# Column-shifted tap tiles written by SBUF-to-SBUF transfers in place of VectorE copies

## The chip, the cores and the metric

One Trainium2 chip, 8 cores. Every core runs the same program on one of the eight images (48 channels, 64 x 64 pixels); no core talks to another. The metric is the device time in microseconds of the slowest core, the median over runs.

## What is computed

An image x passes through four residual steps, each on a group-normalised copy of x (16 groups of 3 channels):

```
x = x + conv0(gn(x))    # 1x1 conv to q,k,v; 3x3 depthwise; channel attention in 8 heads; 1x1 projection
x = x + conv1(gn(x))    # 1x1 conv to 288; 3x3 depthwise; q,k,v of 96; per 8x8 patch irfft2(rfft2(q)*rfft2(k));
x = x + conv2(gn(x))    #   layer norm over the 96 channels; v * that; 1x1 projection to 48
x = x + scan(gn(x))     # 5-tap convolutions carried down, up, right and left over the rows and columns
```

The change touches how the 3x3 convolutions of conv0, conv1 and conv2 get their inputs. A 1x1 convolution followed by a 3x3 depthwise one is computed as one 3x3 convolution: nine taps, each a matmul of shifted pixels with the product of the two weights.

## The kernel before

Work runs in four stages: attention (conv0, "phase 0" in the code), layer 1 and layer 2 (conv1 and conv2, phases 1 and 2), and the scan. The first three go over 8 slabs of 8 rows (512 pixels), each slab in 4 blocks of 128 pixels. The engines run programs of their own (one function per engine) and meet at semaphores.

The normalised x of a pair of slabs is xn (ScalarE, L929). It is split in two float32r parts, xh (xn rounded, L932) and xm (the rest, L1165 in `split_x`; for 16 of the partitions xm holds the whole value). A pair's xh and xm have two buffers; the partition half 0 to 63 holds the even slab of the pair, 64 to 127 the odd one, 10 rows of 64 columns each (8 and one above and below).

The matmuls read `taps`, a tile with 3 slots (one slab each, slot = slab mod 3) and, in each slot, 3 versions of the slab: shifted right by a column (dx = 0), as it is (dx = 1, "the centre") and shifted left (dx = 2). Rows 0 to 63 of the partitions hold xm, 64 to 95 xh, 96 to 127 xh once more. A second tile, `taps_c`, packs 16 channels for 3 column shifts and 2 row shifts into its partitions. In the attention stage the third version is packed differently: the partitions 96 to 127 of versions 0 and 1 hold the left-shifted xm and xh, and version 2 holds 32 channels at three row shifts.

How a slab o >= 1 gets into its slot before the change:

- SyncE (L407 on), whose queue issues the transfers in the order of the slabs, waits for the pair's xm (`parts`) and for the slot (`slot_free` in the attention stage; conv slab o - 3 done in the layers), and issues `move_centre` (L389): xm into partitions 0 to 63 of the centre, xh into 64 to 95, and in the layers xh into 96 to 127 too. In the attention stage it then issues three shifted transfers of 32 partitions (L428), in the layers the two row transfers of dx = 1 (`move_rows`, L398).
- VectorE, in `stage` (L1201), called at a fixed place of its own order two slabs ahead, waits for the centre to land and writes the shifted versions with copies: in the attention stage L1210 and L1211 (32 partitions, from xh and xm) and L1180 (96 partitions, from the centre); in the layers L1177 and L1178 (128 partitions). It then increments `staged`.
- In the layers SyncE waits for `staged` of slab o just before it starts slab o + 1 and issues the row transfers of dx = 0 and 2 out of the shifted versions.
- TensorE waits for `staged` before the slab's first matmul, and for the row transfers before the last pass or passes of a block.

Slab 0 is built by VectorE and ScalarE in two parts without the moves of the centre. Slab 1 of the layers is issued by GpSimd (L561 to L567) instead of SyncE; behind it in GpSimd's order stand the subtractions `low` (L520, qk_lo), which the spectrum matmuls of slab 0 wait for.

TensorE's order in a layer (L785) is: conv block 0 of slab o, the projection of slab o - 3, the spectrum of slab o - 1, conv blocks 1 and 2, the inverse of slab o - 1, the turn of slab o - 2, conv block 3 (slabs 1 and 2 have their first two blocks together). VectorE's `stage`, ScalarE's copies out of PSUM and GpSimd's work are woven into the same slabs. In the attention stage GpSimd also issues the weight loads of the later stages, each held back until a given count of conv blocks is done (L482 to L496).

Of the kernel before, what the change touches and what calls it, by code (L numbers as in the profile page):

```python
# [58 lines left out]
def build(nc, d):  # L59
    ctx = ExitStack()  # L60
    with ctx:
# [205 lines left out]
        def moves(phase, o):  # L267

            if phase and o == 1:
                return (0, 0)  # L270
            whole = (0, 0) if o == 0 else (2, 0) if phase == 0 else (3, 0)
            return (whole[0], 3 if phase == 0 else 6)

        def moved(phase, o):

            before = [moves(n // SLABS, n % SLABS) for n in range(phase * SLABS + o + 1) if n % SLABS % SLOTS == o % SLOTS]
            return 16 * sum(t for t, c in before), 16 * sum(c for t, c in before)

        def wait_centre_moved(eng, phase, o):
            if phase and o == 1:  # L280
                eng.wait_ge(second_centre, 16 * 3 * phase)
            else:
                wait(eng, t_ready[o % SLOTS], moved(phase, o)[0])
# [104 lines left out]

        def move_centre(eng, phase, o):  # L389

            k, e, h = o % SLOTS, (o // 2) % 2, HALF * (o % 2)
            done = second_centre if phase and o == 1 else t_ready[k]
            eng.dma_start(taps[0:HALF, k, 1].bitcast(F32), xm[h:h + HALF, e].bitcast(F32)).then_inc(done, 16)
            eng.dma_start(taps[HALF:HALF + WHOLE, k, 1].bitcast(F32), xh[h:h + WHOLE, e].bitcast(F32)).then_inc(done, 16)
            if phase:
                eng.dma_start(taps[HALF + WHOLE:128, k, 1].bitcast(F32), xh[h:h + WHOLE, e].bitcast(F32)).then_inc(done, 16)

        def move_rows(eng, phase, o, dx):  # L398

            k, e, h = o % SLOTS, (o // 2) % 2, HALF * (o % 2)  # L400
            done = second_rows if phase and o == 1 else c_ready[k]
            src = xm[h + WHOLE:h + C, e] if o and dx == 1 else taps[WHOLE:C, k, dx]
            for dy in range(2):
                at = PART * (3 * dy + dx)
                eng.dma_start(taps_c[at:at + PART, k, 0:STAGED - dy, :].bitcast(F32), src[:, dy:, :].bitcast(F32)).then_inc(done, 16)

        @block.sync  # L407
        def _(sp):
# [6 lines left out]
            for phase in range(3):  # L415
                for o in range(SLABS):
# [12 lines left out]
                    else:  # L429
                        if o == 0:  # L430
                            sp.wait_ge(centre, 2 * phase + 2)
                            move_rows(sp, phase, 0, 1)
                            sp.wait_ge(staged, phase * SLABS + 1)
                            move_rows(sp, phase, 0, 0)
                            move_rows(sp, phase, 0, 2)
                        if o >= 2:
                            if o > 2:
                                sp.wait_ge(staged, phase * SLABS + o)
                                move_rows(sp, phase, o - 1, 0)
                                move_rows(sp, phase, o - 1, 2)  # L440
# [4 lines left out]
                            move_rows(sp, phase, o, 1)  # L445
                        if o == SLABS - 1:
                            sp.wait_ge(staged, phase * SLABS + o + 1)
                            move_rows(sp, phase, o, 0)
                            move_rows(sp, phase, o, 2)
# [13 lines left out]
        def _(pool):  # L463
# [152 lines left out]
        def _(pe):  # L616
# [41 lines left out]
            for o in range(SLABS):  # L658
                if o:
                    pe.wait_ge(staged, o + 1)  # L660
# [34 lines left out]
            def first_conv(l):  # L695

                banks = [ps_qkv[0], ps_qkv[1], ps_f[0], ps_f[1]]
                for part in range(2):
                    for passes in ((1, 4, 7), (0, 3, 6, 2, 5, 8)):
# [5 lines left out]
                        else:  # L705
                            pe.wait_ge(staged, (l + 1) * SLABS + 1)
# [10 lines left out]
            def conv(l, o, k):  # L717
# [7 lines left out]
                if k == 0:  # L725
                    pe.wait_ge(staged, (l + 1) * SLABS + o + 1)
# [369 lines left out]
        def _(dve):  # L1096
# [104 lines left out]
            def stage(phase, o):  # L1201

                k, e, h = o % SLOTS, (o // 2) % 2, HALF * (o % 2)
                if phase == 0:
                    dve.wait_ge(parts, o // 2 + 1)
                    if o < SLOTS:
                        dve.wait_ge(pool_cleared, SLOTS)
                    else:
                        dve.wait_ge(slot_free, o - SLOTS + 1)
# [39 lines left out]
            stage(0, 1)  # L1249
            for o in range(SLABS):  # L1250
                for k in range(BLOCKS):
                    b = BLOCKS * o + k
                    fold(o, k)
                    if k == 2 and o + 2 < SLABS:
                        stage(0, o + 2)
# [134 lines left out]
            for l in range(2):  # L1390
# [6 lines left out]
                stage(l + 1, 1)  # L1397
                for o in range(SLABS):
# [24 lines left out]
                    if o == 1:  # L1423
                        stage(l + 1, 3)
# [212 lines left out]
```

## Time and profile before

| | |
|---|---|
| median of 3 runs | 454.88 us (453.31 to 458.52) |
| the profiled execution | 452.73 us; span from first to last instruction 450.9 us |
| attention stage | about 20 to 75 us |
| layer 1, layer 2 | about 94 to 193 us, 196 to 294 us |
| scan | 297 us to the end |
| busy share of the span | TensorE 83%, VectorE 66%, ScalarE 43%, GpSimd 43% |

In the rows further down PE is TensorE (PEld its weight loads), DVE VectorE, ACT ScalarE, POOL GpSimd, and SPq or POOLq the queue on which SyncE or GpSimd issues transfers. L731 is line 731 of the kernel. A row of a timeline gives the start and the length in microseconds, then line, operation, output <- input, the shape and the count; in brackets stands the idle time of that engine before it and what ended it. A row of the list of lines gives busy time in us and the mean ns of one instruction, then the idle time before it. A row of the stretches gives busy us and instruction count per engine, the granted TensorE clock as a share of full speed, the mean busy share of the 16 DMA engines, and GB/s.

### The profile page before, as it was taken

The page shows a single profiled execution, that of the slowest core. Times are in us where ns is not written, and L with a number is a line of the kernel's source. Part 1 is how long each engine was busy: PE and PEld are TensorE (multiplying, and loading weights), DVE is VectorE, ACT ScalarE, POOL GpSimd, SP SyncE. Part 2 cuts the span into 40 slices and gives each one's busy share as a digit, 9 for nine tenths or more (in the row PEclk, how much of TensorE's full clock was granted, in tenths as well). Part 3 has the DMA queues.
Part 4 walks back from the last instruction along what each step waited for, and adds up shares of the span by engine and source line. Part 5 has one row for each costly group of instructions (what it writes and reads, how often), then busy time and mean ns, then how long its engine had stood idle before and what let it go on. Part 6 is the DMA issues. An engine that isn't in the chain of part 4 may idle for free. (4 is left out here: it accounts for less than half of the span.)

```text
span 450.9 us, 14026 instructions; the slowest of 8 cores (447.8 to 450.9 us)
## 1 busy us (share of the span) xinstructions
PE 376.1 (83%) x5074; PEld 332.5 (74%) x5074; DVE 299.3 (66%) x1332; ACT 192.7 (43%) x612; POOL 195.0 (43%) x410
## 2 busy tenths in 40 slices
PE   0368896659899999648999999669999987999996
PEld 0358795259788988347889998259898866888885
DVE  5826896563667757962677757956777754777774
ACT  1522536245565565344565665258116771111110
POOL 4112100025566667204544455335555543555773
PEclk9996998569999999659999999558999995999998
DMA  6487830025122200006122200000000000000011
GB/s 168 140 169 164 247 69 0 0 41 137 41 66 51 57 8 2 0 15 138 41 65 52 61 3 1 1 3 3 5 4 4 5 3 4 4 4 6 21 30 30
DMA packets 16341, 21.01 MB, mean 47 GB/s; under 512 B 9584, under 2 KB 10624, under 8 KB 16240
## 3 DMA queue, kind: packets, MB, share of 16 engines
q1 hardware_dynamic: 13824, 12.38, 12.1%
q0 software_dynamic: 2016, 6.96, 6.5%
q8 instruction: 40, 0.66, 0.6%
q10 hardware_dynamic: 432, 0.78, 0.6%
q14 instruction: 29, 0.24, 0.2%
HBM read 7.72 MB, written 0.79 MB: 19 GB/s over the span
## 5 line engine op out<-in xcount | busy, mean ns | idle before, releaser
L817 PE MATMUL bank<-fronts,w_part 112*128 112x32 bf16 x2298 | 111.8, 182 | 8.6 <-DVE fronts L1488 4.7
L594 POOL TENSOR_TENSOR below<-fronts 112x64 f32<-112x64 f32 x260 | 75.6, 291 | 77.0 <-DVE fronts L1469 55.6
L817 PEld LDWEIGHTS bank<-fronts,w_part 112*128 112x128 bf16 x2298 | 88.6, 98 | 24.1 <-issue 3.3
L840 PE MATMUL bank<-fronts,w_part 112*128 112x64 bf16 (+1 forms) x1155 | 82.0, 199 | 0.0
L1469 DVE TENSOR_TENSOR fronts<-bank,below 112x32 f32<-112x32 f32 x514 | 73.4, 183 | 6.4 <-PE bank L817 3.1
L731 PE MATMUL bank<-w_conv,taps 128*128 128x288 f32 x504 | 77.2, 299 | 0.2
L731 PEld LDWEIGHTS bank<-w_conv,taps 128*128 128x128 f32 x504 | 70.4, 188 | 1.4 <-ACT v_ring L994 0.3
L840 PEld LDWEIGHTS bank<-fronts,w_part 112*128 112x128 bf16 x1155 | 54.0, 99 | 0.0
L520 POOL TENSOR_TENSOR qk_lo<-qk_now,qk_hi 128x384 fp32r<-128x384 f32 x30 | 31.9, 1067 | 47.9 <-ACT v_ring L994 42.2
L857 PE MATMUL bank<-fronts,one_part 112*128 112x128 bf16 (+3 forms) x195 | 44.1, 233 | 0.8 <-ACTq L1082 0.5
L992 ACT CAST qk_hi<-bank 128x192 fp32r<-128x192 f32 x64 | 21.1, 329 | 43.5 <-PE bank L738 32.9
L753 PE MATMUL bank<-qk_hi,dft 128*128 128x384 f32 (+1 forms) x144 | 38.2, 332 | 1.6 <-POOL qk_lo L520 1.2
L668 PE MATMUL bank<-w_att,taps 128*128 128x288 f32 x196 | 34.8, 322 | 0.0
L1313 DVE TENSOR_TENSOR xs<-xs,bank 128x384 f32<-128x384 f32 (+1 forms) x36 | 17.7, 509 | 24.6 <-PE bank L753 16.5
L1079 ACT COPY cols_in<-bank 48x32 f32<-48x32 f32 x128 | 26.8, 209 | 8.6 <-PE bank L857 5.5
L753 PEld LDWEIGHTS bank<-qk_hi,dft 128*128 128x128 f32 x144 | 25.7, 188 | 5.4 <-POOL qk_lo L520 4.5
L668 PEld LDWEIGHTS bank<-w_att,taps 128*128 128x128 f32 x196 | 29.3, 203 | 0.2 <-DMA taps<-xm 0.2
L738 PE MATMUL bank<-w_conv,taps_c 128*128 128x288 f32 x112 | 23.6, 298 | 1.2 <-DMA taps_c<-taps 1.2
L753 PE MATMUL bank<-qk_lo,dft 128*128 128x384 f32 (+1 forms) x72 | 23.4, 325 | 0.0
L629 PE MATMUL bank<-qk 128*112 128x112 f32 x64 | 13.2, 291 | 11.4 <-DVE v_pix L1245 11.4
L1010 ACT ACTIVATE z<-bank,ln_shift,ln_rstd 128x96 f32<-128x96 f32 x60 | 21.1, 433 | 2.4 <-DVE ln_shift L1344 2.3
L993 ACT COPY qk_now<-bank 128x192 f32<-128x192 f32 x64 | 21.9, 342 | 0.0
(193 smaller groups left out, 669.7 us busy)
## 6 DMA issues: line engine op xcount, KB each, us to landing
taps<-xm SPq DMA_DIRECT2D x19, 160.0 KB, 2.5
taps<-xh SPq DMA_DIRECT2D x31, 80.0 KB, 2.2
raw<-in_raw_small POOLq DMA_DIRECT2D x2, 720.0 KB, 6.1
raw<-in_taps POOLq DMA_DIRECT2D x2, 720.0 KB, 7.7
taps<-xm SPq DMA_DIRECT2D x21, 63.0 KB, 5.8
taps_c<-taps SPq DMA_DIRECT2D x30, 40.0 KB, 2.0
raw<-in_taps POOLq DMA_DIRECT2D x2, 576.0 KB, 7.8
taps_c<-taps SPq DMA_DIRECT2D x30, 36.0 KB, 2.0
```

The lines of the kernel that those rows point to most:

```text
L520: pool.tensor_tensor(qk_lo[:, at, :], qk_now[:, at, :], qk_hi[:, o % 2, at, :].bitcast(F32), ALU.subtract).then_inc(lo_ready, 1)
L594: pool.tensor_tensor(below[0:SPAN, s % BELOWS, at:, :], fronts[0:SPAN, s, at:2, 1:1 + U], upper(s, at, 2 - at)[:, :, 1:1 + U], ALU.subtrac ...
L668: mm = pe.matmul(ps_att[b % QKV_BANKS][:, 0:6 * C], att_pixels(p, o % SLOTS, k), flat(w_att[:, p]), start=(p == 0), stop=(p == ATT_PASSES ...
L731: pe.matmul(ps_qkv[b % 2][:, 0:3 * CQ], pass_pixels(p, o % SLOTS, b), w_conv[l][:, p, :], start=(p == 0), stop=False)
L738: mm = pe.matmul(ps_qkv[b % 2][:, 0:3 * CQ], pass_pixels(p, o % SLOTS, b), w_conv[l][:, p, :], start=False, stop=(p == PASSES - 1))
L753: mm = pe.matmul(spectrum_out(i, n), dft[:, part, f, :], v[:, :, c0:c0 + CQ], start=(t == 0), stop=(t == 2))
L817: mm = pe.matmul(out, w_part[part][0:SPAN, 3 * way + du, :], front[:, :, du:du + U], start=first and du == 0, stop=last and du == 2, skip_ ...
L840: pe.matmul(rest_out(m, part, len(piece)), w_part[order][0:SPAN, 3 * rest_way(run_, m, part) + du, :], front[:, :, du:du + U], start=order ...
L857: mm = pe.matmul(ps_sum[i % 2][:, 0:k * U].rearrange("p (n u) -> p n u", u=U), one_part[0:SPAN, :], upper(first + LAG * part, part, k, ste ...
L993: act.copy(qk_now[:, k, :], ps[:, 0:2 * CQ])
L1079: act.copy(cols_in[HALF * (r % 2):HALF * (r % 2) + C, pw:W:2, r // 2], src[HALF * pw:HALF * pw + C, n - first, :]).then_inc(turned, 1)
L1469: dve.tensor_tensor(fronts[0:SPAN, m, part, 1:1 + U], ps_lower[part][(m // GROUP_SLOTS) % 2][0:SPAN, U * (m % GROUP_SLOTS):U * (m % GROUP_ ...
```

## The change

From slab 1 on all three versions of a slab are written by transfers out of xm and xh. `move_centre` issues, for dx = 1, 0 and 2 in the layers, three transfers each, the shifted ones as 10 runs of 63 columns per partition; in the attention stage two transfers each for dx = 1 and 0, and two more that put xh and xm, shifted left, into partitions 96 to 127 (the fourth group). `move_rows` takes all its rows from xm, shifted the same way. `stage` is gone, and with it the copies L1177, L1178, L1180, L1210 and L1211 for slabs 1 to 7; slab 0 keeps its own. TensorE waits for the transfers of `move_centre` instead of `staged`. SyncE and GpSimd issue a slab's 15 transfers one behind the other, with no wait for `staged`. Where `stage` stood ahead of `mask_ones` (which writes a row of `taps_c`), VectorE now waits for the conv slab that frees the slot.

```diff
         def move_centre(eng, phase, o):
             k, e, h = o % SLOTS, (o // 2) % 2, HALF * (o % 2)
             done = second_centre if phase and o == 1 else t_ready[k]
-            eng.dma_start(taps[0:HALF, k, 1].bitcast(F32), xm[h:h + HALF, e].bitcast(F32)).then_inc(done, 16)
-            eng.dma_start(taps[HALF:HALF + WHOLE, k, 1].bitcast(F32), xh[h:h + WHOLE, e].bitcast(F32)).then_inc(done, 16)
-            if phase:
-                eng.dma_start(taps[HALF + WHOLE:128, k, 1].bitcast(F32), xh[h:h + WHOLE, e].bitcast(F32)).then_inc(done, 16)
+            for dx in (1, 0, 2) if phase else (1, 0):
+                to, of = columns(dx)
+                eng.dma_start(taps[0:HALF, k, dx, :, to].bitcast(F32), xm[h:h + HALF, e, :, of].bitcast(F32)).then_inc(done, 16)
+                eng.dma_start(taps[HALF:HALF + WHOLE, k, dx, :, to].bitcast(F32), xh[h:h + WHOLE, e, :, of].bitcast(F32)).then_inc(done, 16)
+                if phase:
+                    eng.dma_start(taps[HALF + WHOLE:128, k, dx, :, to].bitcast(F32), xh[h:h + WHOLE, e, :, of].bitcast(F32)).then_inc(done, 16)
+            if phase == 0:
+                to, of = columns(2)
+                for dx, src in ((1, xh), (0, xm)):
+                    eng.dma_start(taps[HALF + WHOLE:128, k, dx, :, to].bitcast(F32), src[h:h + WHOLE, e, :, of].bitcast(F32)).then_inc(done, 16)
 
         def move_rows(eng, phase, o, dx):
...
-            src = xm[h + WHOLE:h + C, e] if o and dx == 1 else taps[WHOLE:C, k, dx]
+            to, of = columns(dx) if o else (slice(0, W), slice(0, W))
+            src = xm[h + WHOLE:h + C, e] if o else taps[WHOLE:C, k, dx]
             for dy in range(2):
                 at = PART * (3 * dy + dx)
-                eng.dma_start(taps_c[at:at + PART, k, 0:STAGED - dy, :].bitcast(F32), src[:, dy:, :].bitcast(F32)).then_inc(done, 16)
+                eng.dma_start(taps_c[at:at + PART, k, 0:STAGED - dy, to].bitcast(F32), src[:, dy:, of].bitcast(F32)).then_inc(done, 16)
...
                         if o >= 2:
-                            if o > 2:
-                                sp.wait_ge(staged, phase * SLABS + o)
-                                move_rows(sp, phase, o - 1, 0)
-                                move_rows(sp, phase, o - 1, 2)
                             sp.wait_ge(parts, phase * PAIRS + o // 2 + 1)
                             if o >= SLOTS:
                                 sp.wait_ge(conv_done, BLOCKS * ((phase - 1) * SLABS + o - SLOTS + 1))
                             move_centre(sp, phase, o)
-                            move_rows(sp, phase, o, 1)
...
+                            for dx in (1, 0, 2):
+                                move_rows(sp, phase, o, dx)
...
                 pool.wait_ge(parts, (l + 1) * PAIRS + 1)
                 move_centre(pool, l + 1, 1)
-                move_rows(pool, l + 1, 1, 1)
-                pool.wait_ge(staged, (l + 1) * SLABS + 2)
-                move_rows(pool, l + 1, 1, 0)
-                move_rows(pool, l + 1, 1, 2)
+                for dx in (1, 0, 2):
+                    move_rows(pool, l + 1, 1, dx)
...
                 if o:
-                    pe.wait_ge(staged, o + 1)
+                    wait_centre_moved(pe, 0, o)
...
                 if k == 0:
-                    pe.wait_ge(staged, (l + 1) * SLABS + o + 1)
+                    wait_centre_moved(pe, l + 1, o)
...
-            def stage(phase, o):
-
-                k, e, h = o % SLOTS, (o // 2) % 2, HALF * (o % 2)
-                if phase == 0:
-                    dve.wait_ge(parts, o // 2 + 1)
...
-                    dve.tensor_copy(taps[HALF + WHOLE:128, k, 1, :, 0:W - 1], xh[h:h + WHOLE, e, :, 1:W])
-                    dve.tensor_copy(taps[HALF + WHOLE:128, k, 0, :, 0:W - 1], xm[h:h + WHOLE, e, :, 1:W])
-                wait_centre_moved(dve, phase, o)
-                shifted(phase, o)
...
-                    if o != 1 and o + 2 < SLABS:
-                        stage(l + 1, o + 2)
                     if o + 2 == SLABS - 1:
+                        dve.wait_ge(conv_done, BLOCKS * (l * SLABS + 5))
                         mask_ones(l + 1, SLABS - 1, STAGED - 1)
...
                     if o == 1:
-                        stage(l + 1, 3)
+                        dve.wait_ge(conv_done, BLOCKS * (l * SLABS + 1))
                         mask_ones(l + 1, 3, 0)
```

`columns(dx)` gives the columns written and read: (1 to 63, 0 to 62) for dx = 0, all for dx = 1, (0 to 62, 1 to 63) for dx = 2. What counts the transfers for the waits (`moved`, `wait_centre_moved`) is changed to the new numbers.

## Rows read from the trace of the kernel before

**Rows 1.** Stretches: 20 to 62 us, two of the attention stage, one of layer 1.

```profile
20.00:62.00 42.00, 33.68 (x218) 32.04 (x218) 27.73 (x79) 14.89 (x36) 6.23 (x11) 0.92 0.79 177
24.00:36.00 12.00, 5.96 (x40) 5.26 (x40) 3.58 (x16) 3.38 (x9) 2.15 (x4) 0.94 0.95 183
48.00:60.00 12.00, 10.17 (x75) 9.23 (x73) 10.20 (x26) 4.76 (x13) 1.06 (x2) 1.00 0.95 254
144.00:156.00 12.00, 12.00 (x82) 11.05 (x81) 9.39 (x24) 6.78 (x25) 8.45 (x9) 1.00 0.22 48
```

**Rows 2.** Timeline of TensorE in the attention stage.

```profile
35.43 0.72 PE L629 MATMUL bank<-qk 128*112 128x112 f32 x2 [5.47 <-DVE v_pix L1245]
35.83 2.03 PE L668 MATMUL bank<-w_att,taps 128*128 128x288 f32 x7
...
54.46 0.45 PE L629 MATMUL bank<-qk 128*112 128x112 f32 x2 [1.33 <-DVE v_pix L1245]
...
66.79 1.17 PE L668 MATMUL bank<-w_att,taps 128*128 128x288 f32 x7
```

**Rows 3.** VectorE's copies: one in the timeline, two groups of the list of lines.

```profile
34.61 0.48 DVE L1180 CAST taps<-taps 96x630 fp32r<-96x630 f32 x1 [6.92 <-DMA taps<-xh]
...
L1178 DVE CAST taps<-taps 128x630 fp32r<-128x630 f32 (+2 forms) x18 | 10.4, 577 | 0.0
...
L1180 DVE CAST taps<-taps 96x630 fp32r<-96x630 f32 (+2 forms) x9 | 4.0, 448 | 9.8 <-DMA taps<-xh 9.8
```

**Rows 4.** SyncE's issues of one line or tile (ns min/median/max, starts); landing of L428.

```profile
L428 SPq DMA_DIRECT2D taps<-xm x21: 610/618/1830, 23.7 to 59.0; - x21
...
DMA to landing us min/median/max: 2.1/5.4/9.7
...
L394 SPq DMA_DIRECT2D taps<-xh x7: 592/595/703, 23.0 to 57.0; - x7
```

**Rows 5.** Timeline of TensorE: layer 1, the last row layer 2.

```profile
105.90 2.63 PE L731 MATMUL bank<-w_conv,taps 128*128 128x288 f32 x18
108.37 0.79 PE L738 MATMUL bank<-w_conv,taps_c 128*128 128x288 f32 x4
...
129.23 0.44 PE L753 MATMUL bank<-qk_hi,dft 128*128 128x384 f32 x1 [0.47 <-POOL qk_lo L520]
...
139.56 0.44 PE L753 MATMUL bank<-qk_hi,dft 128*128 128x384 f32 x1 [0.30 <-POOL qk_lo L520]
...
210.89 0.80 PE L738 MATMUL bank<-w_conv,taps_c 128*128 128x288 f32 x4 [1.17 <-DMA taps_c<-taps]
```

**Rows 6.** Timeline of VectorE and of ScalarE in layer 1.

```profile
125.05 0.49 DVE L1177 CAST taps<-taps 128x630 fp32r<-128x630 f32 x1 [1.80 <-DMA taps<-xh]
...
127.24 0.30 ACT L1004 ACTIVATE ln_std<-ln_sum,eps 128x4 f32<-128x4 f32 x1 [1.96 <-DVE ln_sum L1337]
```

**Rows 7.** DMA queue, packets, MB, share of 16 engines: 20.2 to 22.3, 50 to 56 us.

```profile
q1 hardware_dynamic: 272, 0.06, 14.7%
...
q1 hardware_dynamic: 671, 0.29, 18.8%
```

**Rows 8.** GpSimd: slab 1's first issue (timeline, layers 1 and 2); lines.

```profile
99.94 0.54 POOL L393 DMA_DIRECT2D taps<-xm  x1 [4.56 <-DVE xm L1165]
...
201.86 0.59 POOL L393 DMA_DIRECT2D taps<-xm  x1 [15.82 <-DVE xm L1165]
...
L405 POOL DMA_DIRECT2D taps_c<-xm x4 | 2.0, 493 | 0.0
...
L396 POOL DMA_DIRECT2D taps<-xh x2 | 1.0, 498 | 0.0
...
L393 POOL DMA_DIRECT2D taps<-xm x2 | 1.1, 562 | 20.4 <-DVE xm L1165 20.4
...
L477 POOL DMA_DIRECT2D raw<-in_taps x4 | 2.1, 531 | 16.2 <-PE bank L652 12.7 <-PE bank L668 3.5
...
L520 POOL TENSOR_TENSOR qk_lo<-qk_now,qk_hi 128x384 fp32r<-128x384 f32 x30 | 31.9, 1067 | 47.9 <-ACT v_ring L994 42.2
```

More of the change, by code:

```diff
@@ L265, in att_pixels @@
             return tap_pixels(taps[:, slot, t], dy + 2 * k)
[L267 to L272, printed above, removed]
         def moved(phase, o):
-            before = [moves(n // SLABS, n % SLABS) for n in range(phase * SLABS + o + 1) if n % SLABS % SLOTS == o % SLOTS]
-            return 16 * sum(t for t, c in before), 16 * sum(c for t, c in before)
+            slot = [n for n in range(phase * SLABS + o + 1) if n % SLABS % SLOTS == o % SLOTS and not (n >= SLABS and n % SLABS == 1)]
+            centres = sum(0 if n % SLABS == 0 else 6 if n < SLABS else 9 for n in slot)
+            rows = sum(3 if n < SLABS else 6 for n in slot)
+            return 16 * centres, 16 * rows
         def wait_centre_moved(eng, phase, o):
             if phase and o == 1:
-                eng.wait_ge(second_centre, 16 * 3 * phase)
+                eng.wait_ge(second_centre, 16 * 9 * phase)
             else:
@@ L387, in input_of, with columns @@
             return sums[0:SPAN, src, :], next(i for i, (first, k) in enumerate(batches(run_)) if first <= src < first + k)
+        def columns(dx):
+            return [(slice(1, W), slice(0, W - 1)), (slice(0, W), slice(0, W)), (slice(0, W - 1), slice(1, W))][dx]
         def move_centre(eng, phase, o):
@@ L432, in _ @@
                             move_rows(sp, phase, 0, 1)
-                            sp.wait_ge(staged, phase * SLABS + 1)
+                            sp.wait_ge(staged, phase + 1)
                             move_rows(sp, phase, 0, 0)
@@ L444, in _ @@
                             move_centre(sp, phase, o)
-                            move_rows(sp, phase, o, 1)
[L446 to L449, printed above, removed]
+                            for dx in (1, 0, 2):
+                                move_rows(sp, phase, o, dx)
             for q in range(OUT_PARTS):
@@ L705, in first_conv @@
                         else:
-                            pe.wait_ge(staged, (l + 1) * SLABS + 1)
+                            pe.wait_ge(staged, l + 2)
                         for k in (2 * part, 2 * part + 1):
@@ L1199, in stage_first @@
                 split_x(xm[HALF:, 0], slice(HALF, 128), 0).then_inc(parts, 1)
-            def stage(phase, o):
-                k, e, h = o % SLOTS, (o // 2) % 2, HALF * (o % 2)
-                if phase == 0:
-                    dve.wait_ge(parts, o // 2 + 1)
[L1206 to L1209, printed above, removed]
-                    dve.tensor_copy(taps[HALF + WHOLE:128, k, 1, :, 0:W - 1], xh[h:h + WHOLE, e, :, 1:W])
-                    dve.tensor_copy(taps[HALF + WHOLE:128, k, 0, :, 0:W - 1], xm[h:h + WHOLE, e, :, 1:W])
-                wait_centre_moved(dve, phase, o)
-                shifted(phase, o)
             def stage_pair(phase, e):
@@ L1248, in _ @@
             stage_pair(0, 1)
-            stage(0, 1)
             for o in range(SLABS):
@@ L1253, in _ @@
                     fold(o, k)
-                    if k == 2 and o + 2 < SLABS:
-                        stage(0, o + 2)
                     if k == 1 and o % 2 and o // 2 + 2 < PAIRS:
@@ L1396, in _ @@
                 stage_pair(l + 1, 1)
-                stage(l + 1, 1)
                 for o in range(SLABS):
```

## The prediction

> **What bounds the kernel now.** I read the stretches first. In the attention stage (20 to 75 us) TensorE is idle for half of 24 to 36 us and for 15% of 48 to 60 us, and in both stretches the DMA engines are 95% busy; in the body of a conv layer (144 to 156 us) TensorE is busy for all of the 12 us at the full clock (1.00) and the DMA engines for 22% [rows 1]. So the conv bodies are bound by TensorE, and what the change takes from VectorE there pays only where TensorE still waits. The scan, the last third of the span, isn't touched.
>
> TensorE's waits in the attention stage come next. The long one is 5.47 us before 35.43 us, released by VectorE's v_pix; the blocks behind it run at the lower clock, 2.03 us against 1.17 us late in the stage [rows 2]. VectorE was late because its copy for slab 2 had stood 6.92 us behind the DMA of that slab's centre [rows 3]. Other transfers of that queue took up to 9.7 us to land [rows 4]: they were issued while weight loads filled the engines. In the conv layers TensorE's waits are small: 0.47 us at 129.23 us for qk_lo, 0.30 us at 139.56 us, and in layer 2 alone 1.17 us at 210.89 us for the row transfers of slab 1 [rows 5].
>
> **What is removed.** VectorE loses, per slab from slab 1 on, three copies of like length in the attention stage (the row has 0.45 us) and two in each conv layer (0.58 us) [rows 3]: 7 x 1.4 = 10 us and 14 x 1.1 = 15 us. In the conv layers nearly all of it was beside a full TensorE. What it set: at 125.05 us VectorE had waited 1.80 us for a centre transfer, so ln_sum came late, ScalarE waited 1.96 us for it at 127.24 us, its copies of slab 2's last block and so qk_lo came late, and TensorE stood 0.47 us [rows 5, 6]. With VectorE 1.8 + 1.1 us earlier this wait, the 0.30 us at 139.56 us and the like of the first one in layer 2 (0.47 us again) go: −1.2 us. Next late is then VectorE's zsum of the first slabs, which no copy precedes; it stays.
>
> **What is added, attention stage.** A slab had 5 transfers and gets 9. New are the shifted ones, 64 + 32 + 32 + 32 partitions of 10 rows each: 1600 runs of 252 bytes, x7 slabs = 11,200, 700 for each of 16 engines. The trace has such a transfer alone: 256 runs and 16 semaphore writes, 272 packets, 14.7% of 2.1 us x 16 engines, so 18.2 ns a packet. Beside weight loads (50 to 56 us) the SP queue's packets cost 18.8% x 6 x 16 / 671 = 27 ns [rows 7]. That is 12.7 to 18.9 us more of DMA time. From 20 to 62 us the engines are busy for 0.79 x 42 = 33.2 us [rows 1]; the sum is 45.9 to 52.1 us, 3.9 to 10.1 us more than the stretch holds. Slack: slab 7 starts at 66.79 us, 4.8 us after that stretch ends [rows 2]. So the stage changes by −0.9 to +5.3 us. I take 22.5 ns, between the two as loads and moves mix: 15.7 us, an overrun of 6.9 us, +2.1 us. The SP queue (9 x 0.6 = 5.4 us a slab, the first slab's second transfer at 23.0 us [rows 4]) would alone let slab 7 land at about 23 + 7 x 5.4 + 2 = 63 us; it doesn't decide.
>
> I cost the 5.47 us stall at no gain. VectorE no longer waits, but TensorE now waits itself, for six transfers before slab 1 and three more at the end of its first block, issued over some 5.4 us from just ahead of 23.0 us; the last ones fall behind the weight loads that slab 0's first block releases. Before, slab 1's first three blocks ran ahead of that jam and one stood behind it; now all four stand behind it, but the next load (it waits for slab 1's first block) comes later and the jam is shorter. If the stall went after all, it is −5.5 us, and −2.6 us for three blocks back at the full clock.
>
> **What is added, conv layers.** A slab had 9 transfers and gets 15, with 2560 runs in the taps and 608 in the rows where whole rows went before: 198 more packets per engine, 3.6 us at 18.2 ns. For slabs 2 to 7 this has cover: SP needs 15 x 0.59 = 8.9 us [rows 4], a slab lasts 10.3 us (129.23 to 139.56) [rows 5], and a slab's transfers may start when the slab three earlier is done, some 20 us before they are needed. If the cover is gone (issue over 10.3 us) SP sets the pace: a rival below. The two new VectorE waits ahead of mask_ones ask for conv slabs that the old centre waits asked for as well, through SP: nothing.
>
> Slab 1 has no such cover. GpSimd issues it from 99.94 and 201.86 us, when VectorE's xm is there, and TensorE wants the taps at 105.90 (layer 1) and the rows at 108.37 and 210.89 us [rows 5, 8]. GpSimd's issue is 0.493 us for 16 runs, 0.498 us for 32, 0.562 us for 64 and 0.531 us for a load of 128 partitions [rows 8]. The trace has none with 304 to 640 runs. The slope is 0.34 ns a run by the load, nearest in count, and 1.44 ns by the taps move, nearest in kind; below stands a flat 0.5 us. I take 0.9 ns, the middle of the two rows: a transfer of 640 runs 0.562 + 576 x 0.0009 = 1.08 us, of 320 runs 0.76, of 304 runs 0.75. Taps: 1.56 (unshifted) + 2 x (1.08 + 2 x 0.76) = 6.76 us; rows: 0.99 + 4 x 0.75 = 3.99 us; together 10.75 us. As an estimate, landing comes 2.0 us after the last taps issue and 1.5 us after the last rows issue ends. Layer 1: taps at 108.7 us (2.8 late), the block's first part done 2.47 us later at 111.2; rows at 112.2 against 108.37: +3.8 us. Layer 2: 201.86 + 12.25 = 214.1 against 210.89: +3.2 us. Flat: 15 x 0.5 us give 109.0 and 211.0, +0.7 us for both layers; by 1.44 ns 12.6 us of issue, +5.7 and +5.1 us. Behind these issues on GpSimd stands qk_lo of slab 0, 2 x 1.07 us [rows 8]: done at 112.8 us, wanted after the row passes at 112.9 us; covered, barely, and later issues would put their excess on TensorE there too.
>
> The Trainium skill (DMA: Bandwidth & Descriptors, Anatomy of one DMA — SWDGE path) says that generating descriptors costs a GpSimd-issued DMA little and that many can be emitted before the incremental cost shows. By it the flat case holds, and these two terms are +0.7 instead of +7.0 us; the step from 0.498 to 0.562 us speaks against it, the 0.531 us for it.
>
> **Sum.** +2.1 (attention) + 3.8 + 3.2 (slab 1) − 1.2 (VectorE's lateness) = +7.9 us. The profiled execution took 452.73 us (span 450.9 and 1.8 around it), 2.2 us under the median 454.88 of the runs shown: 460.6 us by its own scale, 462.8 us by the median, which I give.
>
> **Rivals.** (a) No change: GpSimd's issue is flat. +0.7 − 1.2 + 2.1 = +1.6 us, 456.5 us. For it: the load of 128 partitions at 0.531 us; against it: slab 1's and slab 2's transfers meet on the engines in 100 to 110 us, 3.6 us more each.
> (b) Faster: the attention stage was VectorE's. Its stall (−5.5), the slow blocks (−2.6) and three later waits for v_pix (2.2 us, the row at 54.46 us the largest with 1.33 [rows 2]) go; with flat issue −10.3 + 0.7 − 1.2 = −11 us, 444 us. For it: VectorE is busy 10.2 of the 12 us from 48 us on [rows 1]. It decides if slab 1's nine transfers land before the weight loads take the engines; against it: the landing times of up to 9.7 us [rows 4].
> (c) Much slower: the SP queue sets the pace of the layers, its price the issue of a 640-run transfer. If the engines hold the issue back as once to 1.83 us [rows 4] and the mean is 0.9 us, a slab takes 13.5 us; slabs 3 to 7 lose 5 x 3.2 us less 8 us of lead, 8 us a layer: +7.9 + 16 = +24 us, 479 us. It decides from a mean of 0.69 us on. Against it: 256 runs (0.618 us) cost hardly more than 32 (0.595 us).
>
> **How the numbers follow.** A measurement of this kernel tells about 1% (4.5 us) from no change. Forecast 0.46, (a) 0.28, (b) 0.16, (c) 0.10. The likeliest case alone: from +0.7 − 1.2 − 0.9 = −1.4 us (453.5) to +10.8 − 1.2 + 5.3 = +14.9 us (469.8). The range goes to 452 at the bottom, leaving most of (b) out, and to 472 at the top for the beginning of (c). Slower by over 1%: forecast and (c), less 0.03 of the forecast that lies under +4.5 us: 0.53; within 1%: (a) and that, 0.31; faster 0.16.
>
> **What would show it.** Right: GpSimd's issues of 640 runs near 1.1 us and those of slab 1 ending near 110.7 us; TensorE waiting 2 to 4 us on a DMA before conv slab 1 in both layers; a DMA share near 0.95 from 22 to 64 us, and TensorE waiting there on DMA instead of v_pix; SP near 0.6 us an issue and no DMA wait in the layers from slab 2 on; the waits for qk_lo gone. Wrong: GpSimd's issues at 0.5 us (then a); no gap of some 5 us before 36 us (then b); SP issuing without a pause through a conv layer (then c).

## The result, and the profile after

The changed kernel is slower: 470.83 us (median, 470.22 to 473.36) against 455.51 us (453.31 to 458.52) of the kernel before on the same chip, a ratio of 1.034 with an interval of 1.027 to 1.041. Executions in which the cores of one die had a lower granted clock than those of the other are left out of the medians and ratios here and below. The forecast was 462.8 us, +7.9 us. The sign was right and the range of 452 to 472 us holds the time; the loss, 15.3 us, is about twice the forecast.

The profiled execution took 470.22 us, its span 468.4 us against 450.9. I cut both spans at the same three instructions of TensorE: the first matmul of the first norm, the first conv matmul of layers 1 and 2, and the first matmul of the scan.

| us | attention stage | layer 1 | layer 2 | scan to the end |
|---|---|---|---|---|
| before | 82.8 | 101.9 | 99.2 | 153.3 |
| changed | 92.9 | 104.3 | 103.8 | 153.2 |
| difference | +10.1 | +2.4 | +4.6 | −0.1 |

This is the slowest core of each execution. Averaged over the eight cores of the same two executions the attention stage takes 81.7 and 90.5 us (+8.8), layer 1 101.7 and 105.0 us (+3.3), layer 2 99.2 and 103.6 us (+4.4).

Where the attention stage stands still, in the timeline of TensorE (start, length, line, operation; in brackets the idle time before and what ended it):

```profile
33.05 2.09 PE L665 MATMUL bank<-w_att,taps 128*128 128x288 f32 x7 [6.27 <-DMA taps<-xm]
46.23 1.06 PE L665 MATMUL bank<-w_att,taps 128*128 128x288 f32 x6 [0.95 <-DMA taps<-xm]
49.56 0.61 PE L665 MATMUL bank<-w_att,taps 128*128 128x288 f32 x1 [2.27 <-DMA taps<-xm]
58.70 0.40 PE L665 MATMUL bank<-w_att,taps 128*128 128x288 f32 x1 [1.67 <-DMA taps<-xm]
65.12 1.37 PE L665 MATMUL bank<-w_att,taps 128*128 128x288 f32 x6 [1.97 <-DMA taps<-xm]
68.06 0.61 PE L665 MATMUL bank<-w_att,taps 128*128 128x288 f32 x1 [1.57 <-DMA taps<-xm]
```

The stall of 5.47 us for VectorE's v_pix [rows 2] is now one of 6.27 us for a transfer, as costed. But five more waits for transfers follow, in slabs 3 to 5, 8.4 us together; before, TensorE waited for none there. The other seven cores show the same: waits for transfers in slabs 3 to 5 in the changed kernel, and before at most one, in slab 1. Taken over the whole stage TensorE waits 14.7 us more for transfers and 9.2 us less for v_pix, and its own running time grows from 56.4 to 61.0 us at the lower clock: these three make the 10.1 us. Slab 7 starts at 78.83 us instead of 66.79. Over 22 to 76 us the stretches show the DMA engines busy (last column but one) and a lower granted clock (last but two):

```profile
22.00:76.00 54.00, 38.92 (x227) 37.17 (x226) 21.25 (x66) 15.48 (x39) 5.91 (x11) 0.78 0.94 188
112.00:124.00 12.00, 7.29 (x40) 6.86 (x39) 0.00 (x0) 2.45 (x12) 9.03 (x15) 0.72 0.87 190
```

In the same 54 us the kernel before has a clock of 0.93 and a DMA share of 0.61. The second row is layer 1 around slab 1, told below. SyncE's queue shows who is held up. Its slabs begin at L394 with the first of two rows; L434 are the last three transfers of a slab:

```profile
42.53 0.56 SPq L394 DMA_DIRECT2D taps<-xm  x1
...
51.30 0.56 SPq L394 DMA_DIRECT2D taps<-xm  x1
...
56.16 3.66 SPq L434 DMA_DIRECT2D taps<-xm  x3
59.92 0.69 SPq L394 DMA_DIRECT2D taps<-xm  x1
...
61.99 2.03 SPq L395 DMA_DIRECT2D taps<-xh  x1
...
68.75 0.56 SPq L394 DMA_DIRECT2D taps<-xm  x1
```

Slabs 4 to 7 begin at 42.53, 51.30, 59.92 and 68.75 us: 8.6 to 8.8 us apart, where the first ones stand 6.0 to 7.0 us apart and nine issues of 0.6 us would take 5.4. Single issues are stretched to 2.03 us, three of L434 to 3.66. The queue never pauses. The same instruction takes 0.6 us elsewhere, so it is held back here; run 7 below shows by what.

In the layers GpSimd issues slab 1 (timeline of GpSimd, layer 1), and TensorE then waits for it (timeline of TensorE; the last row is layer 2):

```profile
110.51 0.54 POOL L394 DMA_DIRECT2D taps<-xm  x1 [4.55 <-DVE xm L1162]
...
112.03 0.75 POOL L394 DMA_DIRECT2D taps<-xm  x1
112.77 0.61 POOL L395 DMA_DIRECT2D taps<-xh  x1
...
115.85 3.20 POOL L411 DMA_DIRECT2D taps_c<-xm  x6
```

```profile
119.47 4.55 PE L728 MATMUL bank<-w_conv,taps 128*128 128x288 f32 x18 [3.04 <-DMA taps<-xh]
123.85 0.69 PE L735 MATMUL bank<-w_conv,taps_c 128*128 128x288 f32 x4
...
138.48 0.91 PE L759 MATMUL bank<-zsum,eye_and_inverse 128*128 128x384 f32 x2 [1.43 <-DVE zsum L1299]
...
224.97 4.69 PE L728 MATMUL bank<-w_conv,taps 128*128 128x288 f32 x18 [5.06 <-DMA taps<-xh]
```

Three things are to be seen. An issue of 640 runs takes 0.75 us, not the 1.08 of the forecast, and the nine issues of taps end at 115.85 us, 5.34 us after the first. The taps are nevertheless 3.6 us under way after that. And the 18 matmuls behind the wait take 4.55 us where they took 2.63 [rows 5]: the clock had fallen towards the lower of its two levels, 1.2 of 2.4 GHz, while TensorE stood. The waits for qk_lo [rows 5] are gone; VectorE's zsum, 1.43 us, stays, as costed.

### The profile page after: what moved, and what is told of

Its sections match the earlier page's. It is cut to its first block and busy times, and to the rows that moved or that the text cites. A ratio compares the mean times of both kernels' runs of the same rounds, so it can differ in the third digit from the quotient of the medians.

```text
span 468.4 us, 14081 instructions; the slowest of 8 cores (464.6 to 468.4 us)
## 1 busy us (share of the span) xinstructions
PE 381.4 (81%) x5074; PEld 340.0 (73%) x5074; DVE 275.5 (59%) x1283; ACT 193.9 (41%) x612; POOL 202.4 (43%) x422
## 5 line engine op out<-in xcount | busy, mean ns | idle before, releaser
L728 PE MATMUL bank<-w_conv,taps 128*128 128x288 f32 x504 | 81.2, 309 | 8.1 <-DMA taps<-xh 8.1
L728 PEld LDWEIGHTS bank<-w_conv,taps 128*128 128x128 f32 x504 | 74.2, 198 | 9.4 <-DMA taps<-xh 8.6
L665 PE MATMUL bank<-w_att,taps 128*128 128x288 f32 x196 | 39.9, 352 | 14.7 <-DMA taps<-xm 14.7
L665 PEld LDWEIGHTS bank<-w_att,taps 128*128 128x128 f32 x196 | 33.3, 228 | 16.2 <-DMA taps<-xm 16.2
L1227 DVE TENSOR_TENSOR qk<-bank,fold_in 128x96 f32<-128x96 f32 x32 | 8.1, 254 | 34.8 <-ACT fold_in L953 34.5
L953 ACT COPY fold_in<-bank 128x144 f32<-128x144 f32 x32 | 8.7, 278 | 38.0 <-PE bank L665 34.2
L750 PE MATMUL bank<-qk_lo,dft 128*128 128x384 f32 (+1 forms) x72 | 23.4, 325 | 0.0
L1361 DVE SCALAR_TENSOR_TENSOR x_rows<-bank,b_out,x_rows 64x512 f32<-64x512 f32 (+1 forms) x18 | 12.3, 685 | 18.5 <-PE bank L776 18.3
```

Source lines behind the costliest of these rows:

```text
L665: mm = pe.matmul(ps_att[b % QKV_BANKS][:, 0:6 * C], att_pixels(p, o % SLOTS, k), flat(w_att[:, p]), start=(p == 0), stop=(p == ATT_PASSES ...
L728: pe.matmul(ps_qkv[b % 2][:, 0:3 * CQ], pass_pixels(p, o % SLOTS, b), w_conv[l][:, p, :], start=(p == 0), stop=False)
L750: mm = pe.matmul(spectrum_out(i, n), dft[:, part, f, :], v[:, :, c0:c0 + CQ], start=(t == 0), stop=(t == 2))
```

## The experiments

In several of them a function says which slabs go the changed way; the others go back to VectorE's copies with all their waits, as before. The table gives each run's ratio to the kernel before on its own chip, and the stages of its profiled execution. Stages of unchanged code differ among these profiles by up to 1.7 us, so smaller differences are left to the ratios. The stages are those of the slowest core; in some runs the cores differ by up to 8 us in the attention stage, and there the mean of the eight cores is given in the text.

| kernel | ratio (interval) | attention | layer 1 | layer 2 |
|---|---|---|---|---|
| 1 attention as before | 1.0165 (1.0122 to 1.0209) | 83.9 | 106.3 | 104.0 |
| 2 layers as before | 1.0172 (1.0130 to 1.0215) | 91.4 | 102.7 | 99.6 |
| 3 layers from slab 2 | 1.0030 (1.0007 to 1.0054) | 82.8 | 101.4 | 99.5 |
| 4 slab 2 held | 1.0345 (1.0305 to 1.0386) | 91.8 | 104.7 | 103.9 |
| 5 one run a partition | 1.0224 (1.0177 to 1.0271) | 90.0 | 105.0 | 101.6 |
| 6 fourth group by VectorE | 1.0100 (1.0068 to 1.0133) | 89.4 | 101.9 | 99.1 |
| 7 changed, no layer-2 loads | 1.0217 (1.0166 to 1.0268) | 83.9 | 105.4 | 103.9 |
| 8 layers from slab 3 | 0.9922 (0.9896 to 0.9949) | 82.6 | 101.0 | 98.1 |
| 9 before, no layer-2 loads | 0.9989 (0.9977 to 1.0002) | 81.8 | 103.5 | 99.3 |
| 10 layers, slab 1 alone | 1.0223 (1.0194 to 1.0252) | 82.4 | 106.3 | 104.8 |
| 11 as 8, and attention slabs 6, 7 | 0.9890 (0.9874 to 0.9905) | 81.8 | 99.6 | 98.1 |
| 12 as 10, slab 2 held | 1.0166 (1.0118 to 1.0215) | 84.1 | 105.5 | 101.5 |

### 1 and 2: which stage loses

```diff
+        def by_dma(phase, o):
+            return o > 0 and phase > 0      # run 1; run 2: phase == 0
```

> The attention stage is as before (centre by two transfers, VectorE's copies), the layers as changed. Theory: the two stages lose by themselves, 10.4 us in attention and 7.0 us in the layers of the traced execution, so this one is 6 to 8 us over the kernel before (1.013 to 1.018) and TensorE still waits 3 and 5 us ahead of conv slab 1. Rival: the losses are linked (a late attention stage or a common lower clock makes part of the layers' loss); then this one is under +4 us.

> Attention as changed, the layers as before. Theory: 9 to 11 us over the kernel before (1.020 to 1.024), with the layers' 102 and 99 us restored. Rival, linked losses: over +12 us or under +7 us.

Measured: 461.65 against 453.55 us, and 461.63 against 453.55 us. The two parts add: 1.65% and 1.72% make the changed kernel's 3.4%. The first came as expected; the second lost some 2 us less than expected, though its interval reaches the expected range. Both halves of the change lose about 8 us on their own, so the causes can be looked for apart.

### 9 and 7: the attention stage, with and without the loads beside it

GpSimd loads layer 2's weights in the attention stage. Both kernels leave these loads out and fill the tile with a constant.

```diff
+            pool.memset(raws[2][:, :, :], 0.001).then_inc(raw_loaded[2], 1)
             def raw_load(l, load):
+                if l == 2:
+                    return
```

> The changed kernel, with GpSimd filling layer 2's raw weights with a constant instead of loading them in the attention stage (left out: the load of layer 2's weights). Theory, that these loads share the engines with the moves of slabs 4 to 6 and so make the SP queue's pace 8.6 to 8.8 us a slab there: the pace stays below 7.2 us, the attention stage loses 3 to 6 us instead of 10.4, and the time is 1.016 to 1.025 of the kernel before. Rival, that the SP queue's own nine issues and runs set the pace: the attention stage still loses 9 us or more, and the time stays above 1.028.

> The kernel before, with GpSimd filling layer 2's raw weights with a constant instead of loading them in the attention stage (left out: the load of layer 2's weights). It is the control of the run of the changed kernel without these loads, whose attention stage took 83.9 us against 92.9 us with them. Theory, that the loads cost the changed kernel time because the added moves stand beside them: before, with its transfers two slabs ahead of need, loses nothing to them, its stage stays within 1 us of 82.8 us and the time is 0.997 to 1.002. Rival, that the loads cost any kernel such time: the stage falls by 4 us or more, and the time to 0.992 or below.

Measured: the changed kernel's attention stage falls by 9.0 us, from 92.9 to 83.9 us; that of the kernel before by 1.0 us, from 82.8 to 81.8 us. By the mean of the eight cores it is 90.5 to 83.2 us and 81.7 to 81.1 us. The control came as expected. In the changed kernel the loads did more than expected: over three quarters of the stage's loss hang on them (7.9 of 10.1 us on the slowest core, 6.7 of 8.8 us by the mean). The timeline of TensorE in run 7, with all its waits of over 1 us for transfers:

```profile
33.77 2.08 PE L669 MATMUL bank<-w_att,taps 128*128 128x288 f32 x7 [7.37 <-DMA taps<-xm]
48.68 2.05 PE L669 MATMUL bank<-w_att,taps 128*128 128x288 f32 x7 [3.46 <-DMA taps<-xm]
...
98.24 6.86 PE L710 MATMUL bank<-w_conv,taps 128*128 128x288 f32 x36 [3.34 <-ACT taps L916]
```

Slab 1's wait is longer than ever, 7.37 us, slab 3's (second row) is still there, and yet the stage, which ends with the third row, lasts only 2.2 us longer than the control's. What is gone are the waits in slabs 4 and 5, 5.2 us in the changed kernel. These two stood beside the loads that are left out; in the changed kernel GpSimd issues them at

```profile
50.47 0.53 POOL L476 DMA_DIRECT2D raw<-in_raw_small  x1 [5.05 <-PE bank L665]
54.63 0.53 POOL L476 DMA_DIRECT2D raw<-in_taps  x1 [3.63 <-PE bank L665]
59.40 0.53 POOL L476 DMA_DIRECT2D raw<-in_taps  x1 [4.24 <-PE bank L665]
```

SyncE's pace follows: in run 7 its slabs 4 to 7 begin at 43.38, 51.31, 57.51 and 63.40 us, so slabs 5 and 6 take 6.2 and 5.9 us where they took 8.6 and 8.8; slab 4, ahead of these loads, still takes 7.9 us, more than the 7.2 us expected. The rest of the gain on these two cores is TensorE's own running time, 54.9 instead of 61.0 us, at a clock of 0.87 instead of 0.78. Over 22 to 76 us the DMA share is 0.76 instead of 0.94: 9.7 us less of the engines' time, 9.0 us less of the stage. In the control the share falls from 0.61 to 0.47, 7.6 us, and the stage by 1.0 us: there the engines were busy for 0.61 of the stretch and had room.

### 5: short runs or bytes

Every shifted transfer moves one run of 639 numbers a partition instead of 10 of 63. The zeros at the edge columns are left out; as many transfers and nearly as many bytes remain.

```diff
-            return [(slice(1, W), slice(0, W - 1)), ...
+            n = rows * W
+            return [(slice(1, n), slice(0, n - 1)), (slice(0, n), slice(0, n)), (slice(0, n - 1), slice(1, n))][dx]
```

> Every shifted transfer is one run of 639 numbers a partition instead of 10 runs of 63; the same number of transfers and nearly the same bytes. (The edge columns then hold a neighbour's pixel instead of zero: the zeros at the edges are left out.) Theory, that the bytes set the time of the DMA engines (in the layers of the kernel before, long runs moved 1.11 MB in 10.1% of 16 engines x 50 us, 13.7 bytes a ns; with short ones 3.19 MB in 39.2% of 16 x 40 us, 12.7 bytes a ns): the engines win 8% of 15.7 us, so the attention stage keeps 8 us or more of its 10.4 us loss, the layers keep theirs, and the time stays at 1.024 to 1.034 of the kernel before. Rival, that the count of short runs is the price: the attention stage loses under 3 us, slab 1's taps land as early as before, and the time falls to 1.01 or less.

Measured: 463.74 against 453.23 us. It lies between the two: the attention stage keeps 7.2 of 10.1 us on the slowest core, 4.6 of 8.8 us by the mean of the eight (86.3 us). The layers, which were expected to keep their loss, keep about 60% of it by the mean (103.9 and 101.8 us, +4.8 of +7.7 us). SyncE's queue over 22 to 76 us (packets, MB, share of 16 engines), first before, then changed, then this run:

```profile
q1 hardware_dynamic: 7211, 3.22, 27.4%
```

```profile
q1 hardware_dynamic: 18783, 6.03, 60.7%
```

```profile
q1 hardware_dynamic: 8736, 6.07, 50.8%
```

The change added 33.3% of 54 us, 18.0 us of all 16 engines. With long runs it is 23.4%, 12.6 us. So the short runs are 30% of the added time and the bytes, 2.8 MB in this stretch, the rest. The 8% of my theory, taken from another stage, was too low. The Trainium skill (DMA: Bandwidth & Descriptors, Specifications) has transfers of less than 512 bytes fall below the line rate; these runs have 252 bytes, and the 18.0 against 12.6 us agree with it.

### 6: less of the added bytes

The layers as before, and in the attention stage the fourth group by VectorE's two copies.

```diff
-            if phase == 0:
-                to, of = columns(2)
-                for dx, src in ((1, xh), (0, xm)):
-                    eng.dma_start(taps[HALF + WHOLE:128, k, dx, :, to]...
+                    dve.tensor_copy(taps[HALF + WHOLE:128, k, 1, :, 0:W - 1], xh[h:h + WHOLE, e, :, 1:W])
+                    dve.tensor_copy(taps[HALF + WHOLE:128, k, 0, :, 0:W - 1], xm[h:h + WHOLE, e, :, 1:W]).then_inc(fourth, 1)
```

> Attention stage as changed but with the fourth group written by VectorE's two copies as before; the layers as before. Two of a slab's four added transfers and 40% of the added bytes go (6.3 of 15.7 us of DMA time). Theory, that the added DMA time beyond a slack of about 7 us (15.7 less the 8.6 us by which the attention stage grew with the layers as before) is the loss: 9.4 less 7 leaves 2 to 3 us, a time of 1.003 to 1.009. Rival, that the wait for transfers in slab 1 and the granted clock that falls after it are the loss whatever the bytes: 6 us or more stay, 1.012 or above.

Measured: 457.98 against 453.23 us, between the two again; the profiled execution keeps 6.6 us of the attention stage's loss, its eight cores between 81.4 and 89.4 us, 85.1 us by the mean (run 2: 89.0). Its timelines of SyncE's queue and of TensorE:

```profile
49.77 5.73 SPq L447 DMA_DIRECT2D taps<-xm  x3
...
60.03 4.61 SPq L447 DMA_DIRECT2D taps<-xm  x3
```

```profile
63.86 2.05 PE L693 MATMUL bank<-w_att,taps 128*128 128x288 f32 x7 [6.28 <-DMA taps<-xh]
```

Three issues took 5.73 us while the loads ran, and slab 5's transfers then came 6.28 us late. A sum over the stage less a slack, as I had it once more, doesn't tell this: with 40% of the bytes gone the queue still meets the loads at slabs 4 and 5. How the loss of the changed kernel divides between the bytes and the moment at which they meet the loads isn't settled by this run.

### 10 and 12: slab 1 of the layers by itself

```diff
+        def by_dma(phase, o):
+            return o == 1 and phase > 0
+                            if o == 2:                              # run 12 alone, in SyncE's order
+                                wait_centre_moved(sp, phase, 1)
```

> Attention stage and slabs 2 to 7 of the layers as before; slab 1 of both layers as changed (all of its 15 transfers issued by GpSimd). Theory, that slab 1's taps land late mostly because SyncE issues slab 2's added transfers into the same engines: with slab 2 as before they land about 2 us after their last issue, TensorE waits 1 to 2 us for them in each layer instead of 3.0 and 5.1, and the time is 1.003 to 1.010. Rival, that transfers from GpSimd's queue land late by themselves: waits of 3 to 5 us stay, and the time is 1.013 or above.

> As the run of slab 1 alone (1.0223, TensorE waiting 2.67 and 4.42 us for slab 1's taps), but SyncE holds slab 2's five unchanged transfers until slab 1's taps have landed, so that nothing of SyncE's queue stands beside them. Theory, that about half of the late landing is transfers beside them and the other half GpSimd's own time for nine issues (5.4 us where three took 1.6 us): TensorE waits 1 to 2.6 us in each layer, and the time is 1.008 to 1.016. Rival, that GpSimd's issues and queue make all of it: the waits stay at 2.5 us or more in layer 1 and 4 us or more in layer 2, and the time at 1.019 or above.

Measured: 463.42 against 453.64 us, and 460.08 against 453.33 us. TensorE at slab 1, layers 1 and 2, first in run 10, then in run 12:

```profile
108.33 4.18 PE L759 MATMUL bank<-w_conv,taps 128*128 128x288 f32 x18 [2.67 <-DMA taps<-xh]
...
215.24 4.69 PE L759 MATMUL bank<-w_conv,taps 128*128 128x288 f32 x18 [4.42 <-DMA taps<-xh]
```

```profile
109.83 3.98 PE L761 MATMUL bank<-w_conv,taps 128*128 128x288 f32 x18 [1.71 <-ACT v_ring L1024]
...
214.55 4.17 PE L761 MATMUL bank<-w_conv,taps 128*128 128x288 f32 x18 [2.29 <-DMA taps<-xh]
```

My theory for run 10 fell: with slab 2's transfers as before the waits are 2.67 and 4.42 us, little less than the changed kernel's 3.04 and 5.06, and the loss is 9.8 us, more than all of the layers lose in run 1. What the change adds to slab 2's transfers isn't it. Run 12 tells that the unchanged ones are part of it: held until slab 1's taps are there, they leave waits of 1.71 and 2.29 us, and the first of these ends with ScalarE's copy, the taps being there by then. In layer 2 the taps land 2.3 us after their last issue ends (212.25 to 214.55 us), where it was 4.1 us in run 10. So in layer 2 about half of the wait is the engines shared with SyncE's next slab, and the other half GpSimd's nine issues, some 5.4 us where three took 1.6 us. The ratio of run 12 lies just above what was expected, and its interval reaches past both theories' bounds. The waits decide this one, and the stages agree: by the mean of the eight cores the two layers lose 10.0 us in run 10 (106.9 and 104.0 us) and 5.3 us in run 12 (104.7 and 101.5 us). The rows show a third piece that neither theory had: the matmuls behind the wait, 4.0 to 4.7 us instead of 2.63.

### 4: slab 2 held in the changed kernel

```diff
                             if o >= 2:
+                                if o == 2:
+                                    wait_centre_moved(sp, phase, 1)
```

> The changed kernel, but SyncE waits until slab 1's taps have landed before it issues slab 2's transfers. Theory: slab 1 is late because slab 2's transfers share the DMA engines with it; alone its taps land about 2 us after the last issue, at 118 us in layer 1 and 222.3 us in layer 2 (traced changed kernel: 119.5 and 225.0), TensorE's waits there shrink from 3.0 and 5.1 to 1.5 and 2.5 us, and with less time at the lower clock the kernel is 4 to 6 us under the changed one, 10 to 12 us over the kernel before. Rival: GpSimd's issue sets the landing, then the waits stay and the time is that of the changed kernel.

Measured: 468.82 against 453.55 us, no better than the changed kernel. TensorE shows why:

```profile
116.48 4.20 PE L730 MATMUL bank<-w_conv,taps 128*128 128x288 f32 x18 [1.47 <-DMA taps<-xh]
...
159.16 0.53 PE L737 MATMUL bank<-w_conv,taps_c 128*128 128x288 f32 x2 [0.44 <-DMA taps_c<-xm]
179.79 0.53 PE L737 MATMUL bank<-w_conv,taps_c 128*128 128x288 f32 x2 [0.69 <-DMA taps_c<-xm]
...
221.20 3.43 PE L730 MATMUL bank<-w_conv,taps 128*128 128x288 f32 x18 [2.38 <-DMA taps<-xh]
```

Slab 1's waits fall to 1.47 and 2.38 us, as in run 12. But SyncE begins slab 2 at 11.1 instead of 5.7 us after the layer's first conv matmul (116.50 less 105.39, against 112.82 less 107.12), needs 9.9 to 10.8 us a slab for its 15 transfers (they start at 116.50, 126.40 and 137.15 us), and a slab of TensorE's lasts 9.8 us where nothing holds it (spectra at 153.07 and 162.85 us in the changed kernel): it never catches up, and waits for rows appear in later slabs that neither the kernel before nor the changed one has, 1.1 us together in layer 1 and 1.9 us in layer 2. They take back most of the 4.3 us won at slab 1. That is rival (c) of the prediction, just beginning. I had expected 4 to 6 us back and counted only the first row.

### 3, 8 and 11: without slab 1, and versions that are faster than both

```diff
+        def by_dma(phase, o):
+            return o > 1 and phase > 0          # run 3; run 8: o > 2 and phase > 0
+            return o > 2 if phase else o > 5    # run 11
```

> Attention as before, slab 1 of the layers as before, slabs 2 to 7 of the layers as changed. Theory: slabs 2 to 7 are covered and only the waits for qk_lo go, so 1 to 2 us under the kernel before (0.996 to 0.998). Rival: slabs 2 to 7 cost something too (SP's 15 issues of 0.65 us fill a slab of 10.3 us, or slab 2's transfers still crowd out slab 1's): 0 to 3 us over it.

> Attention stage and slabs 1 and 2 of the layers as before, slabs 3 to 7 of the layers as changed. Theory, that slab 2's transfers crowd slab 1's row transfers when they are issued together (waits of 1.69 and 2.44 us for slab 1's rows with the change from slab 2 on, none and 1.17 us before): these waits are as before, while some of the saving on the qk_lo waits (0.47, 0.30 and 0.47 us) stays, so the time is 0 to 1.2 us below the kernel before, 0.997 to 1.000. Rival, that the slabs from 3 on cost something by themselves, by their transfers beside everything else: 1.001 to 1.005 as with slab 2.

> Slabs 3 to 7 of the layers as changed (0.9922 by themselves), and slabs 6 and 7 of the attention stage too, whose moves fall behind the weight loads, where the DMA engines stood idle (share 0 from 66 us on). Theory, that the moves cost nothing where the engines have room, while VectorE, for which TensorE waited 0.6 and 1.9 us there, is freed of 1.4 us a slab: 0 to 1.5 us less than 0.9922, so 0.989 to 0.993. Rival, that slab 6's added moves still meet the loads or that VectorE's folds alone set that end: 0.993 to 0.999.

Measured: 454.90 against 453.55 us (run 3), 450.06 against 453.23 us (run 8), 448.97 against 453.64 us (run 11). Run 3 missed its theory; its rows, layers 1 and 2, and under them those of run 8, layer 2:

```profile
110.01 0.80 PE L766 MATMUL bank<-w_conv,taps_c 128*128 128x288 f32 x4 [1.69 <-DMA taps_c<-taps]
...
211.92 0.81 PE L766 MATMUL bank<-w_conv,taps_c 128*128 128x288 f32 x4 [2.44 <-DMA taps_c<-taps]
```

```profile
209.80 0.80 PE L766 MATMUL bank<-w_conv,taps_c 128*128 128x288 f32 x4 [1.11 <-DMA taps_c<-taps]
```

Slab 2's added transfers delay slab 1's rows by 1.69 and 1.3 us, about what the freed VectorE gives back. From slab 3 on nothing is delayed: the rows of slab 1 wait 1.11 us in layer 2 as before [rows 5], in layer 1 not at all, the waits for qk_lo are gone, and run 8 is 0.8% faster than the kernel before, more than expected. Run 11 adds the two slabs of the attention stage that lie behind the loads: 1.1% faster than the kernel before (0.9874 to 0.9905) and the fastest of all. Its interval overlaps with that of run 8, so the ratios don't show what these two slabs add; the mean of the attention stage, 79.8 against 81.5 us in run 8, does. Transfers that lose 15 us as a whole gain 4.7 us where they aren't urgent.

## Why the prediction was only half right

**Attention stage, +2.1 us: this is the step that failed.** The price of the added transfers was right: 18.0 us of DMA time, inside the 12.7 to 18.9 us. What failed is the last part, an overrun of 6.9 us less a slack of 4.8 us, the time by which slab 7 starts after the stretch. With 18.0 us that sum would give 33.2 + 18.0 − 42 − 4.8 = +4.4 us; measured is +10.1 us on the slowest core, +8.8 us by the mean. Runs 5 and 6 contradict the sum itself: their queue added 12.6 and 9.3 us (run 6: 44.6% of 54 us against 27.4%), which by it leaves 1.0 and 4.3 us to spare, and the stage still lost 4.6 and 3.4 us by the mean. The slack stood ahead of slab 7, and the transfers are late at slabs 3 to 5, while GpSimd's weight loads use the same engines, at slabs 4 and 5 those of layer 2. Slab 5 can't draw on what slab 7 has to spare. Runs 7 and 9 agree: without the loads of layer 2 the change costs this stage 2.2 us (83.9 against 81.8), the size that I gave it, by luck, as these loads were in the sum, and with them 10.1. I had seen the two meet ("as loads and moves mix") and used it for the price of a packet, not for the moment. The slower clock, 0.78 instead of 0.93, had no term; TensorE's running time in the stage grew by 4.6 us on the slowest core and by 1.8 us by the mean. How much of that would remain without the waits was not tried.

**The stall of 5.47 us at no gain: right.** It became a wait of 6.27 us for a transfer.

**Slab 1 of the layers, +3.8 and +3.2 us: the mechanism was right, two sizes were off and hid each other.** GpSimd's issue has the load's slope, not the middle of the two: (0.75 − 0.54) us / 576 = 0.36 ns a run, so 15 issues took 8.5 us, not 10.75. With 8.5 us the prediction's own sum gives +1.6 and +1.0 us. The Trainium skill (DMA: Bandwidth & Descriptors, Anatomy of one DMA — SWDGE path) says that the descriptors of such a transfer cost little: the trace agrees, with nine issues in 5.34 us, and in 4.51 us (107.03 to 111.54 in run 5) with a tenth of the runs. By that alone a time nearer to rival (a) than to the forecast should have come. It didn't, because landing took 3.6 and 4.7 us instead of the 2.0 I took, beside SyncE's slab 2 (run 12), and because the matmuls behind the wait lost 1.9 and 2.1 us to the clock, which was in no term. TensorE so reaches the first spectrum 4.7 and 5.6 us later than before. Slab 1 alone cost 9.8 us in run 10, not 7.0.

**VectorE's lateness, −1.2 us: right, and too small.** The waits for qk_lo went; run 8, which has this part nearly alone, gained 3.2 us by the medians, 2.0 us in the two stages of its slowest core and 3.0 us by the mean of the eight. The changed kernel wins back as much: of the 4.7 and 5.6 us 2.4 and 4.6 us are left at the end of the layers.

**Sum of the layers:** predicted +5.8 us; +7.0 us on the slowest core, +7.7 us by the mean of the eight, +8.0 us by run 1: near it, by errors that offset each other.

**The rivals.** (a) fell with the landing times. (b) fell because TensorE took over VectorE's wait. (c) didn't come as a loss, with no wait of TensorE for a transfer from slab 2 on, but its sign did: SyncE issues without a pause from 112.82 us to the end of layer 1's transfers. Slab 2's nine taps take 9.0 us, and from slab 3 on a slab takes 10.2 us (125.85 to 166.78 us for four), where the prediction had 8.9. TensorE takes 9.8 us, so the cover that the prediction saw in a slab of 10.3 us isn't there, and only the lead keeps TensorE from waiting; run 4 shows that 5 us less of it are enough to bring (c) on.

## What to carry to other kernels

Work that moves from a compute engine to the transfers is free only where its data are needed late. Ask of each transfer when it must have landed and what else uses the engines at that moment; a slack that stands later in the stage doesn't help it. Add the cost of the clock to each new wait of TensorE, here about 2 us behind waits of 3 and 5 us. And try such a change for the slabs with lead first: twelve of the 21 slabs were worth 1%, all of them cost 3%.

## What the runs showed of the hardware

- GpSimd's issues of 320 and 640 runs cost 0.60 and 0.75 us against 0.50 and 0.54 us for 32 and 64 runs; the landing of the last taps moved far more, from 2.3 us (run 12) to 4.7 us (changed kernel), with what else was in flight.
- SyncE's issue isn't of fixed length: 0.6 us alone, up to 2.03 us for one in the changed kernel and 5.73 us for three (run 6) where loads filled the engines.
- VectorE's shifting copies, 0.48 us in run 12, took 1.53 and 1.29 us in run 10, where GpSimd's subtraction L544 (108.03 us, 2.24 us for two) ran beside them. On seven of the eight cores the second copy took 1.27 to 1.29 us beside it; on core 3, where the subtraction had ended at 109.69 us and the second copy began at 109.97 us, it took 0.48 us. It was not tried by itself.

```profile
107.87 1.53 DVE L1205 CAST taps<-taps 128x630 fp32r<-128x630 f32 x1 [7.04 <-DMA taps<-xh]
109.33 1.29 DVE L1206 CAST taps<-taps 128x630 fp32r<-128x630 f32 x1
```
